# Two-layer graph network on 8 cores: softmax scalars per pair, tap sums on TensorE, spare products and new instruction orders

### Which function is being tuned?

```python
def _layernorm(x): m = mean(x); v = var(x); return (x - m) / sqrt(v + 1e-5)

def layer0(h, adj, W, a):                       # x: (32, 256, 128), adj: (32, 256, 256)
    h = h @ W
    s = einsum('bnf,f->bn', h, a[:F, 0] + a[F:, 0])
    e = leaky_relu(s, 0.2)[:, :, None]
    att = softmax(where(adj > 0, e, -9e15), axis=2)
    return elu(einsum('bij,bjf->bif', att, h))

def layer1(x, mask, ...):
    xc = transpose(x, (0, 2, 1))
    h = relu(bn(conv1d(xc, conv1_w, 0)))        # one tap, 128 to 128
    h = bn(conv1d(h, conv2_w, 8))               # 17 taps, 128 to 128
    x_conv = transpose(relu(h + xc), (0, 2, 1))
    s = x @ w_se.T + b_se                       # 3 features
    A = exp(-squared_distances(s)) * mask
    x_nmp = A @ relu(x @ w_msg.T + b_msg)
    gi = concat([x_conv, x_nmp]) @ w_ih.T + b_ih
    gh = x @ w_hh.T + b_hh
    r, z = sigmoid(gi_r + gh_r), sigmoid(gi_z + gh_z)
    n = tanh(gi_n + r * gh_n)
    return (1 - z) * n + z * x

h = maximum(_layernorm(x), 0)
x = x + layer0(h, adj, W, a)
h = maximum(_layernorm(x), 0)
x = x + layer1(h, adj, ...)
return x
```

### Which lines change?

- The scalars of the softmax (leaky relu, logits, exponentials, shares) are computed once for a pair, on four blocks, where the first pair had them once for each graph.
- The 8 sums of neighbouring taps are no longer VectorE additions: TensorE multiplies each of two taps by the identity and accumulates in PSUM (two banks), and the split in high and low reads them from there. The last tap is a weight group of its own, so there are 7 groups for 6.
- TensorE gets 12 products of the identity with itself at its start and 24 more in single calls up to the first hidden states. Their results are not read.
- The memset of the ones comes first on VectorE, and ScalarE's first activation waits for that alone.
- The degree products wait for the ones at the ends of the mask; the last graph's wait for the second group of low weights, as its bank is shared.
- The calls on TensorE, ScalarE, VectorE and in part GpSimd stand in a new order. The four masks are on VectorE before and after; masks 0 and 1 move ahead of the second normalisation, masks 2 and 3 to other places.

```diff
@@ -69,7 +69,7 @@
         ihH = sb("ihH", [128, 2 * GATES, D], F32R)
         ihL = sb("ihL", [128, 2 * GATES, D], F32R)
 
-        w2_raw = sb("w2_raw", [128, TAPS + SUMS, D])
+        w2_raw = sb("w2_raw", [128, TAPS, D])
         w2H = sb("w2H", [128, TAPS + SUMS, D], F32R)
         w2L = sb("w2L", [128, TAPS + SUMS, D], F32R)
         bnv = sb("bnv", [128, 2])
@@ -161,6 +161,7 @@
 
         bank = [ctx.enter_context(nc.psum_tensor(f"bank{i}", [128, 512], F32)) for i in range(8)]
         P_wa = bank[7]
+        P_sums = [bank[7], bank[5]]
         P_z, P_y = [bank[0], bank[1], bank[4], bank[5]], [bank[2], bank[3], bank[3]]
         P_hT, P_c1 = [bank[6], bank[2], bank[5]], [bank[7], bank[3]]
...
@@ -286,7 +288,7 @@
 
 
 
-        W2_GROUPS = [(TAPS - 1, TAPS + 4), (TAPS + 4, TAPS + SUMS), (0, 4), (4, 8), (8, 12), (12, TAPS - 1)]
+        W2_GROUPS = [(TAPS, TAPS + 4), (TAPS + 4, TAPS + SUMS), (TAPS - 1, TAPS), (0, 4), (4, 8), (8, 12), (12, TAPS - 1)]
 
         def group_of(k):
             return next(n for n, (k0, k1) in enumerate(W2_GROUPS) if k0 <= k < k1)
...
@@ -412,10 +414,10 @@
                 pool.wait_ge(own.sem, v)
                 pool.tensor_tensor(shift[:, b], shift[:, b], rstd[:, t, b], ALU.mult).then_inc(shift_ready, 1)
 
-            def row_kinds(q):
-
-                t, b = graph_blocks(q)
-                pool.wait_ge(counts_ready, q + 1)
+            def row_kinds(t):
+
+                b = slice(0, BLOCKS)
+                pool.wait_ge(counts_ready, 2 * t + 2)
                 pool.tensor_scalar(counts[:, t, 1, b], counts[:, t, 0, b], -1.0, float(N), ALU.mult, ALU.add)
                 pool.tensor_scalar(has[:, t, 0, b], counts[:, t, 0, b], 0.0, None, ALU.is_gt)
...
             attention_vector()
             row_kinds(0)
-            row_kinds(1)
+            vectors()
             rstd(2, var0, var0_ready, rstd0, rstd0_ready)
             shifts(2, mv0, rstd0, rstd0_ready, shift0, shift0_ready)
-            row_kinds(2)
-            row_kinds(3)
+            row_kinds(1)
             rstd(0, var1, var1_ready, rstd1, rstd1_ready)
             rstd(1, var1, var1_ready, rstd1, rstd1_ready)
-            vectors()
             rstd(2, var1, var1_ready, rstd1, rstd1_ready)
             shifts(2, mv1, rstd1, rstd1_ready, shift1, shift1_ready)
...
@@ -459,10 +459,23 @@
                 pe.wait_ge(a_bc_ready, 1)
                 pe.matmul(P_wa[:, 0:128], a_bc[:, :], WT_sb, start=True, stop=True).then_inc(wa_full, 1)
 
+            def tap_sum(a):
+
+                pe.wait_ge(ident_ready, 1)
+                pe.wait_ge(conv2_loaded[a // 4], 16)
+                if a == 0:
+                    pe.wait_ge(wa_ready, 1)
+                result = P_sums[a // 4][:, D * (a % 4):D * (a % 4 + 1)]
+                pe.matmul(result, ident[:, :], w2_raw[:, 2 * a, :], start=True, stop=False)
+                pe.matmul(result, ident[:, :], w2_raw[:, 2 * a + 1, :], start=False, stop=True).then_inc(sums_full, 1)
+
             def degrees(q):
 
                 t, g = q // 2, q % 2
+                pe.wait_ge(ends_ready, 1)
                 pe.wait_ge(mask_ready[q], 1)
+                if q == 3:
+                    pe.wait_ge(w2_low, 2)
                 for hi in range(HALVES):
                     for hj in range(HALVES):
...
+                pe.wait_ge(*[(w2_low, 1), (y_ready, len(UNITS))][t])
...
@@ -554,7 +567,7 @@
                     last.then_inc(nh_full, 1)
 
 
-            PARTS = [(TAPS + a if a < SUMS else TAPS - 1, 0, a) for a in [SUMS] + list(range(SUMS))]
+            PARTS = [(TAPS + a if a < SUMS else TAPS - 1, 0, a) for a in list(range(SUMS)) + [SUMS]]
             COMMON = len(PARTS)
             PARTS += [(k, 1 + k % 2, k // 2) for k in range(TAPS)]
...
@@ -663,25 +676,58 @@
                     last.then_inc((r_full, up_full, ni_full)[gate], 1)
 
 
+            warm_up(12)
             degrees(0)
+            degrees(1)
+            spare(1)
+            spare(1)
+            spare(1)
             attention_weights()
             neighbours(0)
-            degrees(1)
+            neighbours(1)
+            spare(1)
+            tap_sum(0)
+            tap_sum(1)
+            tap_sum(2)
             project(0)
-            neighbours(1)
+            tap_sum(3)
             project(1)
+            tap_sum(4)
+            tap_sum(5)
+            tap_sum(6)
+            spare(1)
+            tap_sum(7)
             degrees(2)
+            spare(1)
+            spare(1)
+            spare(1)
+            spare(1)
+            spare(1)
+            spare(1)
+            spare(1)
+            spare(1)
+            spare(1)
+            spare(1)
             degrees(3)
             neighbours(2)
+            spare(1)
+            spare(1)
+            spare(1)
+            spare(1)
             project(2)
+            spare(1)
+            spare(1)
+            spare(1)
+            spare(1)
+            spare(1)
             hidden_state(0)
+            residual(0)
             hidden_state(1)
-            residual(0)
+            messages(0)
             conv1(0)
             conv1(1)
-            messages(0)
+            messages(1)
             hidden(0, 0)
-            messages(1)
             common_high(0, 0, 1)
             common_high(0, 1, 2)
             common_high(0, 2, 3)
...
@@ -848,15 +894,15 @@
                 act.wait_ge(deg_full, q + 1)
                 copy(counts[:, t, 0, b], P_z[q][:, DEG:DEG + 2 * HALVES].rearrange("p (h c) -> p h c", c=2)[:, :, 0]).then_inc(counts_ready, 1)
 
-            def weights(u):
-
-                t, b = blocks(u)
-                act.wait_ge(sdiff_ready, u + 1)
+            def weights(t):
+
+                b = slice(0, BLOCKS)
+                act.wait_ge(sdiff_ready, t + 1)
                 act.activation(pexp[:, t, :, b], sdiff[:, t, :, b], ACT.Exp).then_inc(pexp_ready, 1)
 
             def far_part(u):
 
-                act.wait_ge(shares_ready, u + 1)
+                act.wait_ge(shares_ready, UNITS[u][0] + 1)
                 for q, t, g in graphs(u):
                     act.wait_ge(cW_full, q + 1)
...
@@ -883,10 +929,13 @@
 
             def conv2_high(n):
                 k0, k1 = W2_GROUPS[n]
-                if k1 > TAPS:
-                    act.wait_ge(sums_ready, 1 if k1 <= TAPS + 4 else 2)
-                act.wait_ge(conv2_loaded[0 if k1 <= CONV2_CUTS[0][1] else 1], 16)
-                copy(w2H[:, k0:k1, :], w2_raw[:, k0:k1, :]).then_inc(w2_high, 1)
+                if n < 2:
+                    act.wait_ge(sums_full, 4 * (n + 1))
+                    raw = P_sums[n][:, :].rearrange("p (k d) -> p k d", k=4)
+                else:
+                    act.wait_ge(conv2_loaded[0 if k1 <= CONV2_CUTS[0][1] else 1], 16)
+                    raw = w2_raw[:, k0:k1, :]
+                copy(w2H[:, k0:k1, :], raw).then_inc(w2_high, 1)
 
             def hidden_high(u):
...
@@ -976,76 +1025,76 @@
             loads()
             table()
             front(0)
-            w1_weights()
             row_counts(0)
+            row_counts(1)
             front(1)
             attention_weights()
+            w1_weights()
             sums_out(0)
-            row_counts(1)
+            sums_out(1)
             weights(0)
+            conv2_high(0)
             far_part(0)
-            weights(1)
-            sums_out(1)
+            normalise(2, x_sb, rstd0, shift0, shift0_ready, n0, n0_ready[2])
             far_part(1)
             elu(0)
-            normalise(2, x_sb, rstd0, shift0, shift0_ready, n0, n0_ready[2])
+            conv2_high(1)
+            row_counts(2)
+            front(2)
+            conv2_high(2)
             elu(1)
-            front(2)
-            conv2_high(0)
-            row_counts(2)
+            ih_weights()
+            row_counts(3)
             hh_weights()
-            row_counts(3)
-            weights(2)
             sums_out(2)
+            conv2_high(3)
+            weights(1)
             sums_out(3)
-            conv2_high(1)
+            conv2_high(4)
             far_part(2)
+            conv2_high(5)
             hidden_high(0)
+            hidden_whole(0)
+            elu(2)
             hidden_high(1)
-            hidden_whole(0)
             hidden_whole(1)
-            conv2_high(2)
-            conv2_high(3)
+            conv2_high(6)
             conv1_out(0)
-            elu(2)
+            residual(0)
+            message(0)
...
@@ -1058,11 +1107,13 @@
         def _(dve):
             own = Count(dve_done)
 
+            def ones():
+                dve.memset(ones_raw[:, :], 1.0).then_inc(ones_ready, 1)
+
             def constants():
-                v = own.mark(dve.memset(ones_raw[:, :], 1.0))
-                dve.wait_ge(own.sem, v)
+                dve.wait_ge(ones_ready, 1)
                 ends = maskT[:, :, :, :, :].rearrange("p t g h n -> p (t g h) n")[:, :, N:N + 2]
```

(317 more changed lines are left out.)

1 line of the change is left out of this document (removed).

### What did one profiled run look like?

The page is one execution under the profiler, slowest core; times in us unless marked ns, Lnnn a source line. Parts: engine busy times, 40 slices in busy tenths (PEclk is TensorE's granted clock), DMA queues, the critical chain, the costliest instruction groups (busy, mean ns, idle before and its releaser), DMA issues.

```text
span 76.6 us, 1596 instructions; the slowest of 8 cores (75.5 to 76.6 us)
## 1 busy us (share of the span) xinstructions
PE 57.7 (75%) x363; PEld 53.1 (69%) x363; DVE 56.1 (73%) x200; ACT 42.3 (55%) x103; POOL 13.9 (18%) x45
## 2 busy tenths in 40 slices
PE   0000579825397998999999999999999999999300
PEld 0000658724395996899998789998989999888200
DVE  0067577898999868989989368997007479999980
ACT  0001743256973849697489959340729871947320
POOL 4216242017039980000510000000000000000000
PEclk9999999999999999999999999999999999999975
DMA  0889999770000000000000000000000000001024
GB/s 0 170 143 265 291 312 270 181 260 2 0 4 0 0 4 4 0 9 0 0 0 0 0 0 9 0 0 0 0 0 0 13 0 0 0 4 69 0 69 137
DMA packets 2601, 4.24 MB, mean 55 GB/s; under 512 B 288, under 2 KB 1568, under 8 KB 2592
## 3 DMA queue, kind: packets, MB, share of 16 engines
q1 hardware_dynamic: 2160, 3.62, 16.5%
q10 hardware_dynamic: 432, 0.53, 3.0%
HBM read 3.62 MB, written 0.52 MB: 54 GB/s over the span
## 4 chain that ended last, share of the span: by engine, by line
PE 50%; DVE 17%; issue 11%; DMA 10%; ACT 4%; ACTq 2%; DVEq 2%
DMA mid_raw<-mid 10%; PE bank L445 8%; PE bank L446 7%; PE bank L447 7%; PE bank L579 3%; PE bank L580 3%; PE bank L588 3%; PE bank L537 3%; PE bank L493 2%; PE bank L500 2%; DVE st L1079 2%; PE bank L618 2%; DVE sdot L1114 2%; PE bank L491 2%; DVE x L1173 1%
## 5 line engine op out<-in xcount | busy, mean ns | idle before, releaser
L468 PE MATMUL bank<-maskT 128*128 128x2 f32 x16 | 3.7, 342 | 10.5 <-DVE maskT L1070 10.5
L468 PEld LDWEIGHTS bank<-maskT 128*128 128x128 f32 x16 | 3.7, 328 | 10.8 <-issue 10.8
L445 PE MATMUL bank<-diffH,w2H 128*128 128x256 f32 x34 | 10.2, 301 | 0.0
L446 PE MATMUL bank<-diffH,w2L 128*128 128x256 f32 x34 | 9.6, 282 | 0.0
L447 PE MATMUL bank<-diffL,w2H 128*128 128x256 f32 x34 | 9.6, 282 | 0.0
L405 POOL TENSOR_TENSOR rstd<-var,minus_half 128x2 f32<-128x2 f32 (+1 forms) x6 | 5.3, 887 | 15.1 <-DVE var L1092 15.1
L445 PEld LDWEIGHTS bank<-diffH,w2H 128*128 128x128 f32 x34 | 6.4, 189 | 0.4
L446 PEld LDWEIGHTS bank<-diffH,w2L 128*128 128x128 f32 x34 | 6.4, 189 | 0.1
L447 PEld LDWEIGHTS bank<-diffL,w2H 128*128 128x128 f32 x34 | 6.4, 189 | 0.0
L1266 DVE TENSOR_TENSOR aff<-aff,adjT_sb 128x512 f32<-128x512 f32 x4 | 2.7, 690 | 4.5 <-ACT aff L935 4.4
L819 ACT ACT_TABLE_LOAD x1 | 1.3, 1283 | 7.3 <-DVE maskT L1065 7.3
(11 more groups left out here) (163 smaller groups left out, 194.6 us busy)
## 6 DMA issues: line engine op xcount, KB each, us to landing
adjT_sb<-adjT SPq DMA_DIRECT2D x3, 256.0 KB, 10.8
w_raw<-conv SPq DMA_DIRECT2D x1, 576.0 KB, 10.9
w_raw<-conv SPq DMA_DIRECT2D x1, 512.0 KB, 8.7
out<-c SPq DMA_DIRECT2D x4, 128.0 KB, 1.8
ih_raw<-ih SPq DMA_DIRECT2D x1, 384.0 KB, 10.9
adjT_sb<-adjT ACTq DMA_DIRECT2D x1, 256.0 KB, 5.9
x_sb<-tokens SPq DMA_DIRECT2D x1, 256.0 KB, 9.3
hh_raw<-hh SPq DMA_DIRECT2D x1, 192.0 KB, 10.7
```

Of the source, the lines that this page charges most:

```text
L445: pe.matmul(result, wH, mH, start=start, stop=False, skip_group_check=shared)
L446: pe.matmul(result, wL, mH, start=False, stop=False, skip_group_check=shared)
L468: last = pe.matmul(P_z[q][:, DEG + 2 * hi:DEG + 2 * hi + 2], maskT[:, t, g, hj, 128 * hi:128 * (hi + 1)], maskT[:, t, g, hj, N:N + 2], sta ...
```

### How long did it take before?

| what | value |
|---|---|
| time, median of 3 runs | 78.41 us (78.31 to 78.49) |
| the profiled execution's own time | 78.09 us |
| its span on the slowest core | 76.6 us (all cores 75.5 to 76.6) |
| PE, matmuls | 57.7 us busy, 75% |
| DVE (VectorE) | 56.1 us busy, 73% |
| ACT (ScalarE) | 42.3 us busy, 55% |
| POOL (GpSimd) | 13.9 us busy, 18% |
| mean granted clock of the cores | 0.980 to 1.000 |

### Faster or slower?

Change in run time: +7.3%.

The changed kernel takes 83.98 us (83.88 to 84.12), against 78.36 us before: ratio 1.073, 95% interval 1.066 to 1.080. It is slower by 5.6 us, and the predicted 74.9 us (73.0 to 77.0) missed on the other side of no change. The profiled execution took 83.88 us.

What follows compares the result with a forecast made beforehand. It took TensorE's full stretch as fixed in length and VectorE's work ahead of it as setting its start. Gains of 2.6 and 1.3 us, less 0.4 us, made 3.5 us: 74.9 us, range 73.0 to 77.0.

Steps and rivals of the forecast that it cites:

- TensorE's full stretch keeps its length: From about 30 to 71 us TensorE is full; useful products unchanged, so its length stays and only its start can move.
- the sign: Whole kernel: faster than before by over 0.2%, chance 0.90; within 0.2%, chance 0.03; slower, chance 0.07.
- The 0.4 us taken off for new waits: VectorE must deliver weights and differences to a TensorE that comes sooner; 0.4 us subtracted from the gain.
- The prediction's slower case: Spare products and tap sums stand in the path, low weights gate last degrees, full stretch meets late operands: 79.0 us; chance 0.07.
- The clock's gain from the spare products, 1.3 us: Ahead of the full stretch, spare products bring the upper clock earlier; transposes and first convolution give about 1.3 us.
- VectorE's saved work and the earlier table load and masks, 2.6 us: Ahead of the full stretch: tap additions 1.3 us, shares 1.0, earlier start 1, less 0.7 for low weights; together 2.6 us.
- the 1 us that was allowed for an earlier start: At the kernel's front: an earlier table load and earlier masks start the first layer some 1 us sooner.
- the 3.5 us that was forecast: Whole kernel: total gain, 3.9 us less 0.4 us for new waits.

### Why was the prediction wrong?

**The cause of the outcome.** The new order of calls on VectorE put seven long operations with two operands in SBUF back to back, beside a GpSimd operation on four elements that the second pair needs. That operation took 4.61 us, where the same one took 0.23 us before the change. ScalarE's normalisation and with it all that ScalarE had queued behind it came late, and TensorE stood for 3.53 us (3.51 to 3.54 us on all eight cores) in the middle of what had been a full stretch. Behind the idle time its granted clock was 0.50, the 1.2 GHz level, for about 9 us on the slowest core. With one wait added to VectorE, so that GpSimd finds a gap, the kernel took 76.6 us for 84.0 us. With the lateness left in, and the idle time filled with products that nobody reads, it took 80.3 us and the clock stayed up. Half of the 7.4 us is the stall, and half the clock. Against them stand the 1.6 us that the kernel gains once the stall is out (78.2 to 76.6 us); the balance is the loss that was measured, 5.6 us.

**The step that TensorE's full stretch keeps its length, so that only its start can move.** The stretch is the one from about 30 to 71 us in the kernel before. This step failed, and with it the sign. The start did move: the convolution's first product came at 31.12 us for 32.33 us, medians of the eight cores. But the stretch grew by more. Its length was argued from TensorE's own work, which is the same. But a full stretch is full because every operand comes in time, and the change rewrote the orders on all the engines that bring them. The prediction asked whether VectorE had time enough (3.38 of 5.00 us busy from 60 to 65 us). It didn't ask what stands at each place of VectorE's order, nor what GpSimd does there.

**The 0.4 us taken off for new waits.** This is the term that was mis-sized. The wait of the second pair's transposes was 3.53 us by itself, and the clock that it cost came to 3.7 us more; together 7.4 us by the run with the added wait. The prediction's slower case named late operands, at 79.0 us with a chance of 0.07, but priced them as waiting time alone: TensorE's clock was in the sum only as a gain of the spare products, never as a loss behind an idle time.

**The clock's gain from the spare products, 1.3 us.** Right in mechanism and near in size. With the stall out, the spare products were worth 1.5 us: 76.6 us with them and 78.1 us without. TensorE's products of 128 columns at the front started some 0.11 us apart, where they had started 0.21 us apart.

**VectorE's saved work and the earlier table load and masks, 2.6 us.** The work did shrink: VectorE was busy 54.0 us for 56.1 us. But without the spare products, and with the stall taken out by the added wait, the kernel took 78.1 us, the same as before (ratio 0.999, interval 0.994 to 1.003), so these parts brought nothing together. On the slowest core the first degree products started at 7.96 us for 8.44 us, 0.5 us of the 1 us that was allowed for an earlier start. The masks of the second pair were written sooner, at 15.85 and 16.72 us for 19.17 and 19.84 us, but the last graph's degrees now share a bank with the tap sums and wait for low weights: they started at 20.46 us, where the degrees of both graphs had started at 20.41 us. The second normalisation of the first pair began 1.3 us sooner in its first half (24.50 us for 25.83 us) and only some 0.3 us sooner in its second (26.06 us for about 26.35 us), as VectorE put the second pair's attention in between. The error was to add up VectorE's removed operations as if it alone set the path. The traces point to the new wait on the shared bank as what held the time where it was; no run took that wait out, so this stays a reading.

**What the change would have been.** With the wait added it is 76.6 us, 1.6 us under the 78.2 us of the kernel before in the same comparison, ratio 0.978. That would have lain inside the predicted range, near its upper end of 77.0 us, but the gain is less than half of the 3.5 us that was forecast, and all of it goes when the spare products go.

**The profile and the notes.** The Trainium skill, "SBUF — State Buffer", section "Who interferes with whom", says that a VectorE instruction with two SBUF inputs contends with a GpSimd instruction that reads SBUF. This case's traces agree: 0.23 us beside short operations with gaps, 0.73 us beside one long operation, 4.61 us beside seven. No run changed the number of operands alone. The same section calls the shared ports an exclusive lock, and says of VectorE's two-port modes that the engine which issues first has them for the whole instruction while the other is fully blocked. The measurement here goes further than one instruction: GpSimd's operation didn't get in when the first of VectorE's finished, but only when the row of them ended. Reading GpSimd's rows against VectorE's new order with the rule on two inputs would have raised the chance of slower. The Trainium skill, "TensorE: Matmul & The Clock Gate", section "What's actually happening", has TensorE's clock set by how busy it has been. This case agrees in both directions, with a granted clock of 0.50 behind the idle time and of 1.00 when it was filled.

### What carries over to other kernels?

When a change rewrites the order on an engine, look at what a third engine does beside each run of its operations: a GpSimd operation of four elements can cost as much as the whole run of VectorE's. A wait in the right place can be a gain; 0.61 us of VectorE's time bought 7.4 us. Price a stall on a busy TensorE at more than its length, since the clock can go with it: here 3.7 us for the stall and 3.7 us for the clock, and stalls of other lengths were not measured. Don't count what spare products give without asking which idle times remain.

### What did the runs show of the hardware that was not expected?

- GpSimd's operation on 128x4 elements did not end before seven consecutive VectorE operations had, from 33.52 to 38.13 us. In all eight cores of the changed kernel it took 4.52 or 4.61 us, since VectorE's order is the same in each.
- The fall of the clock costs differently on each core. From 42 to 44 us the eight cores were at a granted clock of 0.50 to 0.61; from 46 to 48 us one was back at 1.00 while most were still at 0.50. The spans went with it, 79.4 us at a mean clock of 0.978 on the core that was back first and 82.3 us at 0.925 on the slowest, and the slowest core sets the time.
- The page of the kernel before prints a granted clock of 1.00 for the front, although its products start 0.21 us apart, as behind the stall at a granted clock of 0.50, and not 0.11 us, as at 1.00. There the distance between starts tells the level, and the clock's row doesn't.
